# Second mixture's routing and scatter inside the first phase's pipeline, and the context load on ScalarE's queue

## The edit

The best-two routing becomes a stage `r2` that runs once per four batches in the first phase's pipeline, with a running count for each expert. Each expert has a region of its own in the scratch tensor, so that a token's place needs only the counts so far; the scatters go out from the first phase, from an eight-deep ring of rows, which also carry both weights and the number of the first expert. A short block `phase_plan_two` then works out the blocks and zeroes the tail of each expert's last block. In the expert phase each block's address comes from a register and VectorE picks the weight. The zeroing of the packed scratch tensor and the store and reload of the rows go. The second attention's keys are built at half their width, with a queries tile in two halves (the other rows zero); `s2_wide` becomes a ring of five rounds in place of two batches. The context load of each batch moves from the sync engine to ScalarE. The orders of the first phase and of layer 3's phase are new lists on all engines.

```diff
 def a0_sync(...):
-    yield
-    wait_past(sync, h, 'c2_attended', DEPTH)
-    sync.dma_start(L['ctx'][:, h.lane, :, 0:D], a['ctx_1024'][b]...).then_inc(h.sem(f'ctx_in{h.lane}'), 16)
 def a0_scalar(s, h, a, k, W, L, scratch):
+    yield
+    wait_past(s, h, 'c2_attended', DEPTH)
+    s.dma_start(L['ctx'][:, h.lane, :, 0:D], a['ctx_1024'][h.batch]...).then_inc(h.sem(f'ctx_in{h.lane}'), 16)
 def s2_tensor(...):
-        pe.matmul(ps[0:T, 0:4 * T], own(L, h, 's2_qT')[:, c * T:(c + 1) * T],
-                  L['s2_keys'][:, c, (r % 2) * 4 * T:(r % 2 + 1) * 4 * T], start=False, stop=True
+        pe.matmul(ps[0:T, 0:4 * T], L['s2_qT'][:, r % 2, c * T:(c + 1) * T], L['s2_keys'][:, c, :],
+                  start=False, stop=True
 def s2_scalar(...):
-    copy_biased(s, h, h.at('s2_qk'), own(L, h, 's2_qT'), ps[:, 0:KD * T], W['bq2'], 's2_q')
+    s.wait_ge(*h.at('s2_qk'))
+    for half in range(2):
+        rows = slice(64 * half, 64 * half + 64)
+        for c in range(KD):
+            last = s.activation(L['s2_qT'][rows, half, c * T:(c + 1) * T], ps[rows, c * T:(c + 1) * T], ACT.Identity,
+                                bias=W['bq2'][rows, c:c + 1])
+    last.then_inc(h.sem('s2_q'), 1)
 def s2_vector(...):
-        v.scalar_tensor_tensor(L['s2_keys'][:, c, :].rearrange("p (j t) -> p j t", j=CH),
-                               kT.unsqueeze(1).broadcast_to([P, CH, T]), W['bk2'][:, c:c + 1],
-                               W['headmask'][:, :].unsqueeze(2).broadcast_to([P, CH, T]), ALU.add, ALU.mult
+        v.scalar_tensor_tensor(L['s2_keys'][:, c, :].rearrange("p (j t) -> p j t", j=4),
+                               kT.unsqueeze(1).broadcast_to([P, 4, T]), W['bk2'][:, c:c + 1],
+                               W['headmask'][:, 0:4].unsqueeze(2).broadcast_to([P, 4, T]), ALU.add, ALU.mult
...
-        wait_past(v, h, 'm2_turned', 2)
+        if 4 * h.batch + r >= WIDE:
+            v.wait_ge(h.sem('m2_turned'), 4 * h.batch + r - WIDE + 1)
 def m2_sync(...):
-    sync.dma_start(scratch['moe_x2'][b * BASE_ROWS:(b + 1) * BASE_ROWS, :]..., k['zeros']...)
...
-    sync.dma_start(scratch['moe_in'][b * T:(b + 1) * T, :], own(L, h, 'm2_y')...)
 def m2_tensor(...):
+    if h.batch and h.batch % TOGETHER == 0:
+        pe.wait_ge(h.sem('r2_step'), R2_STEPS * (h.batch // TOGETHER - 1) + R2_PLACED)
+def r2_tensor(pe, h, a, k, W, L, scratch):
+    if not ends_group(h):
+        return
+    g = h.batch // TOGETHER
+    yield
+    pe.wait_ge(h.sem('r2_step'), R2_STEPS * g + R2_TAKEN)
+    pe.wait_ge(*h.at('m2_logits'))
+    ranks_of(pe, k, L['ps_m2b'], L['r2_taken'][:, :, :], k['counted'][:, g % 2, :], TOGETHER
+             ).then_inc(h.sem('r2_ranked'), 1)
+def r2_gpsimd(gp, h, a, k, W, L, scratch):
+    if not ends_group(h):
+        return
+    g = h.batch // TOGETHER
+    for b in range(TOGETHER * g, TOGETHER * (g + 1)):
+        for c in range(2):
+            yield
+            gp.wait_ge(h.sem('r2_step'), R2_STEPS * g + R2_INDEXED)
+            gp.indirect_dma_start(scratch['moe_x2'],
+                                  bass.IndirectOffsetOnAxis(ap=L['r2_index'][:, c, b:b + 1], axis=0),
+                                  L['m2_y'][:, b % Y_DEPTH, :], None
+                                  ).then_inc(k['pool_dma'][f'scattered2{g % 2}'], 16)
+def r2_vector(v, h, a, k, W, L, scratch):
+    # done(): increments r2_step and waits for it, 30 times a group
+    v.wait_ge(*h.at('m2_logits'))
+    done(v.tensor_reduce(top, p, AX.X, ALU.max))
+    done(v.tensor_tensor(p, p, spread(top, full), ALU.subtract))
+    yield
+    v.wait_ge(h.sem('r2_exp'), g + 1)
+    done(v.tensor_reduce(total, p, AX.X, ALU.add))
...
+    for c, slot in enumerate((slot0, slot1)):
+        yield
+        done(v.tensor_tensor(hots[c], hots[c], tmp, ALU.mult))
+        done(v.tensor_reduce(slot, hots[c], AX.X, ALU.add))
+        done(v.tensor_copy(L['r2_index'][:, c, lo:lo + n], slot))
+def phase_plan_two(nc, a, k, scratch, K2, prefetch):
...
+            @block.sync
+            def _(sync):
+                prefetch(sync)
+            @block.gpsimd
+            def _(g):
...
+                g.wait_ge(m.sem('tails'), 1)
+                for e in range(E):
+                    g.indirect_dma_start(scratch['moe_x2'], bass.IndirectOffsetOnAxis(ap=tail[:, e:e + 1], axis=0),
+                                         k['zeros'][:, :], None).then_inc(m.sem('tail_zeroed'), 16)
+                for group in (B // TOGETHER - 2, B // TOGETHER - 1):
+                    g.wait_ge(*sent(k, group))
+                g.wait_ge(m.sem('tail_zeroed'), 16 * E)
+            # one matmul of the counts; 19 small dependent VectorE steps
 def phase_experts_two(...):
+                    at = sync.value_load(K2['block'][0:1, j:j + 1], min_val=0, max_val=E * PLACES // BLK)
+                    sync.dma_start(rows[:, j % RING, :], blocks[bass.ds(at, 1), :, :].rearrange("o p w -> (o p) w")
...
+                    v.tensor_scalar(weight[:, j % 3, 0:1], rows[:, j % RING, D + 2:D + 3], K2['expert_of'][:, j:j + 1],
+                                    rows[:, j % RING, D + 1:D + 2], ALU.is_equal, ALU.mult
+                    v.tensor_tensor(weight[:, j % 3, 1:2], weight[:, j % 3, 0:1], rows[:, j % RING, D:D + 1], ALU.add
 def later_phases(...):
-            phase_route_two(nc, a, k, scratch, K2, lambda sync, s: load_experts_two(nc, sync, s, a, scratch, X))
-            phase_scatter(nc, k, scratch, scratch['moe_in'], scratch['moe_x2'], K2['slot'], K2['weight'], 2)
+            phase_plan_two(nc, a, k, scratch, K2, lambda sync: load_experts_two(nc, sync, sync, a, scratch, X))
```

More of the change, by code:

```diff
@@ L53 @@
 NBLK = (2 * TOKENS) // BLK + E - 1
+PLACES = TOKENS + BLK
+ROW2 = D + 3
 class Machine:
@@ L133 @@
 DEPTH = 7
+WIDE = 5
 VH = 32
 TURNED = 6
-BASE_ROWS, SPARE_ROWS = NBLK * BLK // B, E * CAP // B
+SPARE_ROWS = E * CAP // B
+Y_DEPTH = 8
 class Turn:
@@ L174, in own, with round_of @@
     return tile[:, h.batch % tile.shape[1], :]
+def round_of(L, h, r):
+    return L['s2_wide'][:, (4 * h.batch + r) % WIDE, :]
 def wait_past(queue, h, name, back):
@@ L371, in a0_scalar @@
     ps = L['ps_a0']
+    yield
+    wait_past(s, h, 'c2_attended', DEPTH)
+    s.dma_start(L['ctx'][:, h.lane, :, 0:D], a['ctx_1024'][h.batch].rearrange("(c p) d -> p c d", p=SC)
+                ).then_inc(h.sem(f'ctx_in{h.lane}'), 16)
     for c in range(KD):
@@ L964, in m2_vector @@
     yield
-    if h.batch >= 2:
-        v.wait_ge(*h.paired('moe_in_out', 2))
-    normed_to(v, h, 'm2', L, res, own(L, h, 'm2_y'))
+    if h.batch >= Y_DEPTH:
+        v.wait_ge(*sent(k, (h.batch - Y_DEPTH) // TOGETHER))
+    normed_to(v, h, 'm2', L, res, own(L, h, 'm2_y')[:, 0:D])
     yield
@@ L976, in m2_vector, with sent, ranks_of @@
                     ).then_inc(h.sem('m2_logits'), 1)
+TOGETHER = 4
+R2_SHIFTED, R2_TAKEN, R2_PLACED, R2_INDEXED, R2_STEPS = 2, 17, 24, 30, 30
+def sent(k, g):
+    return k['pool_dma'][f'scattered2{g % 2}'], 32 * TOGETHER * (g // 2 + 1)
+def ranks_of(pe, k, ps, taken, counted, n):
+    pe.matmul(ps[0:T, 0:n * E], k['tri'][0:T, 0:T], taken.rearrange("p b e -> p (b e)"), start=True, stop=False)
+    for b in range(n - 1):
+        later = n - 1 - b
+        pe.matmul(ps[0:T, (b + 1) * E:n * E].rearrange("p (b e) -> p b e", e=E), k['ones'][0:T, 0:T],
+                  taken[:, b:b + 1, :].broadcast_to([T, later, E]), start=False, stop=False)
+    return pe.matmul(ps[0:T, 0:n * E].rearrange("p (b e) -> p b e", e=E), k['ones'][0:T, 0:T],
+                     counted.unsqueeze(1).broadcast_to([T, n, E]), start=False, stop=True)
@@ new lines, in spread, with ends_group @@
+def spread(ap, shape):
+    return ap.unsqueeze(2).broadcast_to(shape)
+def ends_group(h):
+    return h.batch % TOGETHER == TOGETHER - 1
+def r2_tensor(pe, h, a, k, W, L, scratch):
[7 more added lines that the diff above has]
+             ).then_inc(h.sem('r2_ranked'), 1)
@@ new lines, in r2_scalar @@
+def r2_scalar(s, h, a, k, W, L, scratch):
+    if not ends_group(h):
+        return
+    g = h.batch // TOGETHER
+    p = k['logits2'][:, TOGETHER * g:TOGETHER * (g + 1), :]
+    yield
+    s.wait_ge(h.sem('r2_step'), R2_STEPS * g + R2_SHIFTED)
+    s.activation(p, p, ACT.Exp).then_inc(h.sem('r2_exp'), 1)
+def r2_gpsimd(gp, h, a, k, W, L, scratch):
+    if not ends_group(h):
+        return
+    g = h.batch // TOGETHER
+    for b in range(TOGETHER * g, TOGETHER * (g + 1)):
[6 more added lines that the diff above has]
+                                  ).then_inc(k['pool_dma'][f'scattered2{g % 2}'], 16)
@@ new lines, in r2_vector, with done, reached @@
+def r2_vector(v, h, a, k, W, L, scratch):
+    if not ends_group(h):
+        return
+    g = h.batch // TOGETHER
+    lo, n = TOGETHER * g, TOGETHER
+    full = [T, n, E]
+    p = k['logits2'][:, lo:lo + n, :]
+    eq, tmp, taken = L['r2_eq'][:, :, :], L['r2_tmp'][:, :, :], L['r2_taken'][:, :, :]
+    hots = [L[f'r2_oh{c}'][:, :, :] for c in range(2)]
```

(192 more changed lines are left out.)

186 lines of the change are left out of this document (47 added, 139 removed), and 654 rows, old and new, of tables (FIRST_ORDER, FOURTH_ORDER).

## What the kernel has to compute

```python
logits = xf @ w_gate + b_gate
probs = jax.nn.softmax(logits, axis=-1)
top_p, top_i = jax.lax.top_k(probs, K)           # K = 2, E = 8, FF = 1024
...
for e in range(E):
    active = expert_mask[e]
    mask = active.any(axis=0)
    cumsum = jnp.cumsum(mask) - 1
    indices = jnp.where(mask, cumsum, -1)
    sel = jnp.where(mask[:, None], xf, 0.0)
    h = jax.nn.gelu(sel @ w_fc[e] + b_fc[e], approximate=True)
    eo = h @ w_fcproj[e] + b_fcproj[e]
    rp = jnp.where(mask[:, None], top_p[rows, jnp.argmax(active, axis=0)][:, None], 0.0)
    out = out.at[indices].add(eo * rp)
```

## Where the time went without the edit

| what | value |
|---|---|
| time, median of 3 runs | 2703.95 us (2700.75 to 2711.93) |
| the profiled execution's own time | 2702.22 us, span 2700.5 us |
| busy over the span | PE 2232.5 (83%), DVE 1473.5 (55%), ACT 990.9 (37%), POOL 547.2 (20%) |
| first phase, last routing logits | 1427.64 us |
| expert weights w_fc, w_out | 8 + 8 transfers of 1024.0 KB |
| accumulator, output bias | 3584.0 KB, 1024.0 KB, the same queue |
| PEld waits for one_ctx, 400 to 1300 us | 28.1 us in 14 waits |

### One profiled run, no edit

The page is one execution under the profiler, slowest core; times in us unless marked ns, Lnnn a source line. Parts: engine busy times, 40 slices in busy tenths (PEclk is TensorE's granted clock), DMA queues, the critical chain, the costliest instruction groups (busy, mean ns, idle before and its releaser), DMA issues. The chain is left out here.

```text
span 2700.5 us, 41919 instructions
## 1 busy us (share of the span) xinstructions
PE 2232.5 (83%) x14919; PEld 1873.0 (69%) x14919; DVE 1473.5 (55%) x3741; ACT 990.9 (37%) x2496; POOL 547.2 (20%) x976
## 2 busy tenths in 40 slices
PE   3998999899889999999971039999996889889992
PEld 2776777777777777877640039999995678667781
DVE  3477788778768778878863214444442455511102
ACT  0345545554545545545540013333331434311110
POOL 0222222222222222322210530000000334300004
PEclk7999999999999999999995569999997999889996
DMA  5001010111011101011007630000003233152314
GB/s 169 18 8 39 24 39 28 35 31 38 24 38 40 40 25 42 25 38 34 27 29 280 183 101 19 19 19 20 19 17 103 83 93 95 44 147 92 94 48 117
DMA packets 148217, 160.90 MB, mean 60 GB/s; under 512 B 24000, under 2 KB 138336, under 8 KB 147888
## 3 DMA queue, kind: packets, MB, share of 16 engines
q1 hardware_dynamic: 136336, 140.77, 17.3%
q0 software_dynamic: 6144, 14.72, 1.8%
q10 hardware_dynamic: 5536, 2.76, 0.4%
HBM read 107.68 MB, written 50.52 MB: 59 GB/s over the span
## 5 line engine op out<-in xcount | busy, mean ns | idle before, releaser
L1888 ACT ACTIVATE experts_moe_hiddenT<-experts_moe_h_ps,experts_moe_bias 128x128 f32<-128x128 f32 x504 | 143.7, 368 | 305.1 <-PE experts_moe_h_ps L1846 305.1
L1846 PEld LDWEIGHTS experts_moe_h_ps<-experts_moe_xT,experts_moe_w_now 128*128 128x128 f32 x2016 | 236.9, 194 | 5.7 <-DVE experts_moe_xT L1900 2.5
L1846 PE MATMUL experts_moe_h_ps<-experts_moe_xT,experts_moe_w_now 128*128 128x128 f32 x2016 | 237.6, 277 | 1.9 <-DVE experts_moe_xT L1900 1.9
L1858 PE MATMUL experts_moe_o_ps<-weights_w_out,experts_moe_hiddenT 128*128 x1008 | 227.9, 380 | 0.0
L1858 PEld LDWEIGHTS experts_moe_o_ps<-weights_w_out,experts_moe_hiddenT 128*128 128x128 f32 x1008 | 187.0, 190 | 22.5
L2555 PE MATMUL experts_o_ps<-experts_w,experts_hT 128*112 128x256 f32 x640 | 139.5, 379 | 0.0
L2573 ACT ACTIVATE experts_hT<-experts_h_ps 128x224 f32<-128x224 f32 (+1 forms) x128 | 51.7, 404 | 228.5 <-PE experts_h_ps L2543 228.5
L2555 PEld LDWEIGHTS experts_o_ps<-experts_w,experts_hT 128*112 128x112 f32 x640 | 112.8, 177 | 24.1
L2543 PE MATMUL experts_h_ps<-experts_xT,experts_w 128*128 128x224 f32 (+1 forms) x512 | 123.3, 402 | 0.0
L1864 PE MATMUL experts_moe_h_ps<-all_ident,weights_b_fc 64*128 64x64 f32 x1 | 0.4, 361 | 146.7 <-PEq L76 146.7
L789 PE MATMUL one_ps_s<-one_s_keys,one_s_qT 128*112 128x448 f32 x256 | 120.4, 552 | 0.0
(11 more groups left out here) (413 smaller groups left out, 5422.1 us busy)
## 6 DMA issues: line engine op xcount, KB each, us to landing
experts_w<-in_L_ffn_W_dram SPq DMA_DIRECT2D x16, 1024.0 KB, 6.1
one_ctx<-in_ctx_dram SPq DMA_DIRECT2D x32, 375.0 KB
four_ctx<-in_ctx_dram SPq DMA_DIRECT2D x32, 375.0 KB
weights_w_fc<-in_L_ffn_w_fc_dram SPq DMA_DIRECT2D x8, 1024.0 KB, 14.0
weights_w_out<-in_L_ffn_w_fcproj_dram SPq DMA_DIRECT2D x8, 1024.0 KB, 12.5
scratch_moe_x<-all_zeros SPq DMA_DIRECT2D x32, 253.0 KB
experts_moe_rows<-scratch_moe_x SPq DMA_DIRECT2D x63, 128.5 KB, 2.0
scatter_scatter_rows<-scratch_moe_in SPq DMA_DIRECT2D x64, 112.0 KB, 3.5
```

The lines of the kernel that those rows point to most:

```text
L1846: mm = pe.matmul(h_ps[use % 4][:, f % 4 * P:(f % 4 + 1) * P], w_now[:, j % 2, c, f * P:(f + 1) * P], xT[:, j % 2, c * P:(c + 1) * P], star ...
L1858: mm = pe.matmul(o_ps[j % 2][:, 0:D], hT[:, j % 2, f * P:(f + 1) * P], w_out[:, bass.ds(e, 1), f, :].rearrange("p o n -> p (o n)"), start= ...
L1888: s.activation(hT[:, j % 2, f * P:(f + 1) * P], h_ps[use % 4][:, f % 4 * P:(f % 4 + 1) * P], ACT.Gelu_apprx_tanh, bias=bias[:, j % 2, f:f ...
```

## Timing with the edit

Change in run time: -3.8%.

The changed kernel takes 2604.62 us (median of 4 runs, 2602.01 to 2606.46) against 2706.34 us of the kernel before beside it (4 runs): a ratio of 0.9623, 95% interval 0.9600 to 0.9647, 101.7 us less. The profiled execution took 2606.46 us, its span is 2604.7 us against 2700.5.

A forecast was written before the change was run, and what follows sets the result against it. The prediction took a serial section, not TensorE, to bound the kernel between the first phase's last routing logits and the first expert matmul, and PE the expert phase. Its sum: 2704 - 80 + 2 = 2626 us, range 2592 to 2660.

The forecast's parts named there:

- the section between the phases: From the last routing logits to the first matmul of the expert phase: 87 us in place of 167, a gain of 80.
- The main cause: Routing block, row reload and all but the last group's scatters leave the serial gap before the expert phase, gaining 80 us.
- The routing chain of the last group: After the last logits: about 30 small dependent VectorE steps with their hops, 9 us.
- eight scatters: After the last logits, only 8 scatters remain in the gap before the expert phase, 10 us.
- the change of block: Between the last logits and the first expert matmul, switching blocks takes 7 us.
- the loads: Before the expert phase: 16 weight transfers, accumulator and biases, 20.5 MB, still take 57 us.
- The eight tail scatters: Before the expert phase, they and the plan hide under the weight loads, adding no time.
- The step that failed: In the first phase, VectorE, GpSimd, ScalarE and context-wait effects taken together lose 2 us.
- may return some: First phase: fewer store and zero transfers and an earlier context load may return some of 28 us of PE waits.
- fewer store and zero transfers: First phase: together with a context load ahead of its use, may return some of 28 us of PE context waits.
- 1.1 us a batch saved against 1.6 us a batch added on VectorE: First phase: half the key work saves about 1.1 us a batch; 30 steps per four batches add 1.6 a batch.
- The strongest way to the other side: First-phase in-order queues stall 3 us in each of 32 batches, 96 us, giving 2720 us; slower had chance 0.02.

## Looking back

### Why the prediction was right on the time and wrong on the first phase

The time forecast was 2626 us, 2592 to 2660, with 0.95 for faster; measured were 2604.62 us. The direction and the range held, with 21 us of the gain not foreseen. That the total came within the range owes something to luck: the section between the phases fell short by 6.5 us, and the first phase was off by 28.4 us the other way.

- **The main cause was named and holds.** The routing of the second mixture left the serial section between the phases. From the last routing logits to the first hidden matmul the kernel took 168.8 us before and 95.3 after, 73.5 of the 95.8 us between the two profiled executions. A kernel with everything of the change but this move took 2694.9 us, 0.5% under the kernel before; the move, and the zeroing that goes with it, brings it to 2604.6.
- **The section was forecast at 87 us and is 95.3.** The routing chain of the last group was put at 9 us and is 8.3; eight scatters at 10 are 9.8. Two terms were too small: the change of block, 7 forecast and 9.6 measured, and the loads, 57 forecast and 63.9 measured. The forecast counted the weights, the accumulator and the output bias alone. The eight tail scatters put another 1.06 MB through the same DMA engines, an estimate of 2.8 us at 380 GB/s, and the last stretch ran slower (349 GB/s from 1480 to 1490 us). The rest of the 6.9 us is not accounted for. PE starts when two small loads of norm values have landed, but the accumulator ahead of them (issued at 1472.65, landed 19.7 us later) had landed only 0.4 us earlier, so they cost next to nothing by themselves.
- **The step that failed is the first phase, forecast at 2 us lost.** Its last logits come 26.4 us earlier. The forecast had three things too small or wrong:
  - It treated the waits for the context as something that "may return some" of 28 us, and gave it no figure of its own in the 2 us. In the kernel before, the sync engine issued each context load behind four stores and zeroing transfers of another batch, some 60 us after the buffer was free in the first case, mostly 6 to 9 us ahead of use. Moving that issue alone in the kernel before took it from 2708.45 to 2674.96 us, and its last logits came 29.3 us earlier. More than the waits themselves can come back, since TensorE's granted clock had fallen to 0.50 (1.2 GHz) behind many of them: between 200 and 1300 us the kernel before spent 61 us there and the changed one 14. By estimate the difference, at half speed, is 24 us of TensorE work at most, and no kernel measured it apart from the waits.
  - It named fewer store and zero transfers but gave them no price of their own. With the rework but with routing as before, the first phase ended at 1415.8 us; with the 32 zeroing transfers taken out of it, at 1383.7. The changed kernel is rid of them, because each expert has a region of its own and only tails have to be zeroed.
  - It set 1.1 us a batch saved against 1.6 us a batch added on VectorE and took the rest as free. The saving is 0.93 us a batch (two operations, from 1143 to 676 ns). Both are on the path: 28 us of key time put back cost 22 us, and the changed kernel ends its first phase 17.5 us later than the one without routing and zeroing, for 8 groups of about 7 us of VectorE steps and 64 scatters, less the store of the rows.

  From kernel to kernel the last logits moved by -29.3 us with the early context load alone, by +17.5 with the rest of the rework (the load on ScalarE, narrower keys, the ring, new orders), by -32.1 with the zeroing taken out, and by +17.5 with the routing in and the store out: -26.4 in all. The forecast has no term for the first +17.5. In it the first logits come 20.2 us later, of which the context loads on ScalarE are a part: with them back on the sync engine the changed kernel's first logits come 8.5 us earlier. What else in the new orders delays them was not separated. Each figure is the difference of two single traces and can be off by some 6 us.
- **The strongest way to the other side did not occur.** It was a stall of 3 us in each batch, 96 us in all, from chain and scatters in the in-order queues. The measured price of the two, less the store of the rows, was 17.5 us in all: VectorE was busy 85% of the steady state after (341.87 of 400 us) and GpSimd 33%, so the pieces fitted between others.
- **The named half of the change, ScalarE as the issuer, is a loss.** What helps is the place in the order. With all context loads on the sync engine, issued as the buffers come free, the changed kernel took 2591.64 us, 13 less. ScalarE needed 18.48 us to issue seven loads at the start, and PE waited 11.93 us for its first copy; how the 13 us split between the start and the later loads was not settled. The Trainium skill, "DMA: Bandwidth & Descriptors", section "Issuing engines are not separate DMA queues", says that transfers started by different engines run on the same 16 DMA engines and interleave, and that a second issuing engine saves only the time to start them. The runs agree as far as they go: with the loads back on the sync engine PE's waits for the context stayed out of its seven longest (2.5 us and up, between 300 and 1300 us). The issue time, which left the sync engine where nothing computes, was added to ScalarE, whose copies PE waits for.

### What to carry to other kernels

Look for global steps between two pipelines (a sort, a scatter, a zeroing) and ask what layout lets each group be placed with running counts alone; regions of fixed size per expert removed both the serial block and the zeroing here. Test the parts of a rework one by one: here the early load alone was worth 33.5 us, and the load with narrower keys, new orders and ScalarE as issuer only 13.6. Read for each load how long its buffer has been free when it is issued: a load that stands behind stores in an in-order queue can be moved without another buffer or engine, and here that was worth 33.5 us of 2708. Put loads on a computing engine's queue one at a time, not as a burst at the start.

### What was not expected of the hardware

- An issue is not of fixed length. One context load takes ScalarE 0.27 us in the steady state, seven in a row take 18.48 us, single ones among them up to 4.2. On the sync engine the first 1 MB weight loads take 0.4 to 0.8 us each and the fifth 6.84.
- A load of a few hundred norm values, 1 KB, held the sync engine for 12.95 us behind 3.5 MB of accumulator, which took 19.7 us to land. The first expert rows could not be issued before 1488.69 us.
- 8.3 MB of zero stores, spread over a first phase in which the DMA engines were busy 12% of the time, cost 32 us there; put behind the weight loads they cost 36 us. Both are differences of single traces; between the medians the second place was 12.7 us slower.
- The new order of layer 3's phase gave nothing: from the last hidden matmul of the expert phase to the last routing logits of layer 3 it took 306.9 us against 302.2 (one trace each).
